# Layer 0 attention of a Flamingo-style block: probabilities formed with keys as rows

## The diff under test

In layer 0 the subtraction and the turned probabilities go. The first scores are kept for the row maxima alone. Per sequence (two units, index `q`) the maxima are split into an fp32r part and its remainder, turned by two transposes to 16 rows and copied to SBUF; the scores are formed a second time with keys as rows (the key block as weights, 256 query columns moving), and a product of the negated selector `nsel` with the turned maxima is added into the same sum. ScalarE applies exp from PSUM straight into `pex`, which moves against the values as weights of 32 columns each; the four head pairs write four strips of 32 partitions of one bank. The result is copied out, turned by two transposes and normalised. The double banks go, `ALONE` becomes 17, and later stages of a tile come two ticks later.

```diff
+CW = 32
-TWO = 12
-ALONE = 15
+ALONE = 17
...
+            def split_maximum(q):          # VectorE
+                a, src = A[0], mx[:, 2 * (q % 2):2 * (q % 2) + 2, :]
+                dve.wait_ge(a.max_done, 2 * (q + 1))
...
+                ops.tensor_copy(mxs[:, q % 2, :, 0, :], src).then_inc(a.mh_ready, 1)
+                dve.wait_ge(a.mh_ready, q + 1)
+                ops.tensor_tensor(mxs[:, q % 2, :, 1, :], src, mxs[:, q % 2, :, 0, :].bitcast(F32), ALU.subtract
+                                  ).then_inc(a.ml_ready, 1)
...
+            def exp_half(q, i):            # ScalarE
+                a = A[0]
+                act.wait_ge(a.st_done, 2 * q + i + 1)
+                if q >= 2:
+                    act.wait_ge(a.av_done, q - 1)
+                nc.scalar.activation(pex[:, q % 2, 2 * i:2 * i + 2, :], bank[TB[i]][:].rearrange("p (j c) -> p j c", j=2),
+                                     ACT.Exp, scale=a.scale).then_inc(a.p_ready, 1)
+            def mt_copy(q):
+                a = A[0]
+                act.wait_ge(a.mt_done, q + 1)
...
+                copy(mt[:, q % 2, :], bank[TB[0]][0:MR, 0:2 * P]).then_inc(a.mt_ready, 1)
+            def oc_copy(q):
+                a = A[0]
+                act.wait_ge(a.av_done, q + 1)
...
+                copy(oc[:], bank[VB][:, 0:2 * P]).then_inc(a.oc_ready, 1)
...
+            def turn_maximum(q):           # TensorE
+                a = A[0]
+                pe.wait_ge(a.ml_ready, q + 1)
+                if q:
+                    pe.wait_ge(a.p_ready, 2 * q - 1)
+                for i in range(2):
+                    done = nc.tensor.transpose(bank[TB[0]][0:MR, i * P:(i + 1) * P],
+                                               mxs[:, q % 2, i].rearrange("p r h -> p (r h)").bitcast(F32), ident[:])
+                done.then_inc(a.mt_done, 1)
+            def key_rows(q, i):
+                a, (t, b2) = A[0], divmod(q, 2)
+                pe.wait_ge(a.mt_ready, q + 1)
...
+                if i and q:
+                    pe.wait_ge(a.p_ready, 2 * q)
+                for j in (2 * i, 2 * i + 1):
+                    o, heads = bank[TB[i]][:, j % 2 * 2 * P:(j % 2 + 1) * 2 * P], slice(j * P, (j + 1) * P)
+                    rows = qt[:, t % 2, b2].rearrange("p g s -> p (g s)")
+                    for r in range(2):
+                        nc.tensor.matmul(o, kbd[:, t % RING, b2, r, heads], rows, start=(r == 0), stop=False)
+                    done = nc.tensor.matmul(o, nsel[:, heads], mt[:, q % 2, :], start=False, stop=True)
+                done.then_inc(a.st_done, 1)
+            def value_columns(q):
+                a = A[0]
...
+                    pe.wait_ge(a.y_done, q)
+                pe.wait_ge(a.p_ready, 2 * (q + 1))
+                for j in range(a.npair):
+                    done = nc.tensor.matmul(bank[VB][CW * j:CW * (j + 1), 0:2 * P], a.values_of(j, q),
+                                            pex[:, q % 2, j, :], start=True, stop=True)
+                done.then_inc(a.av_done, 1)
+            def turn_values(q):
+                a = A[0]
+                pe.wait_ge(a.oc_ready, q + 1)
+                for i in range(2):
+                    done = nc.tensor.transpose(bank[VB][:, (2 + i) * P:(3 + i) * P], oc[:, i * P:(i + 1) * P], ident[:])
+                done.then_inc(a.turned, 1)
...
             def tick0(n):                  # TensorE
...
-                if 0 <= n - 2 < a.total:
-                    values(a, n - 2)
-                if n < a.total:
-                    p_transposes(a, n)
+                if 0 <= i - 1 < 2 * TT:
+                    key_rows(i - 1, odd)
+                if not odd and 0 <= i - 2 < 2 * TT:
+                    value_columns(i - 2)
+                if odd and i < 2 * TT:
+                    turn_maximum(i)
+                if odd and 0 <= i - 2 < 2 * TT:
+                    turn_values(i - 2)
```

More of the change, by code:

```diff
@@ L39 @@
 VW = 72
+CW = 32
+DEN = 8
+MR = 16
 VPAD = 80
@@ L61 @@
 SB2 = 3
+TB = (PB, SB)
 BACK = ((2, 3, 2, 3), (2, 2, 3, 3))
-TWO = 12
 X_TWO = 2
-ALONE = 15
+ALONE = 17
 WARM = (12, 4, 6, 4)
 ZEROS = 10
-BESIDE = {0: (((0, 15),), ((0, 16),)), 1: (((0, 17),), ()), 2: (((0, 18),), ((0, 19),)), 3: (((0, 20),), ()),
[6 rows of a table removed]
+BESIDE = {0: (((0, 17),), ((0, 18),)), 1: (((0, 19),), ()), 2: (((0, 20),), ((0, 21),)), 3: (((0, 22),), ()),
[6 rows of a table added]
           20: (((1, 10),), ((1, 11),)), 21: (((1, 12),), ()), 22: (((1, 13),), ((1, 14),))}
@@ L228, in __init__ @@
         self.pts_ready = sem(n + "pts_ready")
+        self.max_done = sem(n + "max_done")
+        self.mh_ready = sem(n + "mh_ready")
+        self.ml_ready = sem(n + "ml_ready")
+        self.mt_done = sem(n + "mt_done")
+        self.mt_ready = sem(n + "mt_ready")
+        self.st_done = sem(n + "st_done")
         self.av_done = sem(n + "av_done")
+        self.oc_ready = sem(n + "oc_ready")
+        self.turned = sem(n + "turned")
         self.y_done = sem(n + "y_done")
@@ L248, in values_of, with columns, used @@
     def values_of(self, pair, b):
-        at = (pair * BATCH + b) * VW
-        return self.vbd[:, at:at + VW]
+        w = CW if self.layer == 0 else VW
+        at = (pair * BATCH + b) * w
+        return self.vbd[:, at:at + w]
+    def columns(self, e, start, n):
+        return self.vbd[64 * e:64 * e + 64, 0:4 * BATCH * CW].rearrange("p (j b w) -> p j b w", b=BATCH, w=CW)[
+            :, :, :, CW // 2 * e + start:CW // 2 * e + start + n]
+    @property
+    def used(self):
+        return self.st_done if self.layer == 0 else self.scored
     def diagonal(self, half, start, step, n):
@@ L262, in part, with s_bank @@
         return (u // 2, [u % 2]) if self.layer == 0 else (u, [0, 1])
[L264 to L285, removed]
+    def s_bank(self):
+        return SB2 if self.layer == 0 else SB
     def x_bank(self, t):
@@ L347, in build @@
 def build(nc, x_in, ctx_t, ctx_in, g_xattn, g_ffn, w0, s_gate, s_up, s_down, wc_t, bc, gate_t, w1, ident_in,
-          kmask0, kmask1, sel_in, wt_out, out):
+          kmask0, kmask1, sel_in, nsel_in, wt_out, out):
     with ExitStack() as stack:
@@ L356, in build @@
         kbd = sb("kbd", [P, RING, 2, 2, 512], F32R)
-        vbd0 = sb("vbd0", [P, 4 * BATCH * VW + VPAD])
+        vbd0 = sb("vbd0", [P, 4 * BATCH * CW + VPAD])
         vbd1 = sb("vbd1", [P, 2 * BATCH * VW + VPAD])
@@ L397, in build @@
         qt = sb("qt", [P, 2, 2, G, SEQ], F32R)
-        mx = sb("mx", [P, 2, 8])
+        mx = sb("mx", [P, 4, 8])
+        mxs = sb("mxs", [P, 2, 2, 2, 8], F32R)
+        mt = sb("mt", [MR, 2, 2 * P], F32R)
+        nsel = sb("nsel", [MR, 4 * P], F32R)
         dt_ = sb("dt_", [P, 2, 512])
         pt = sb("pt", [P, 2, 512])
-        pts = sb("pts", [P, 2, 4, P])
+        pex = sb("pex", [P, 2, 4, 2 * P])
+        pts = pex[:].rearrange("p s j c -> p (s j c)")[:, 0:8 * P].rearrange("p (s j c) -> p s j c", s=2, c=P)
+        oc = sb("oc", [P, 2 * P])
         rc = sb("rc", [P, 2, 16])
@@ L437, in build @@
         i_loaded = sem("i_loaded")
+        n_loaded = sem("n_loaded")
+        nsel_ready = sem("nsel_ready")
         g_loaded = sem("g_loaded")
@@ L467, in value_ones @@
             for e in range(2):
-                ops.memset(a.diagonal(slice(64 * e, 64 * e + 64), 64 + e, 2, 1), 1.0).then_inc(a.ones_ready, 1)
+                dst = a.columns(e, DEN, 1) if a.layer == 0 else a.diagonal(slice(64 * e, 64 * e + 64), 64 + e, 2, 1)
+                ops.memset(dst, 1.0).then_inc(a.ones_ready, 1)
                 eng.wait_ge(a.ones_ready, e + 1)
@@ L484, in _ @@
             sp.dma_start(x[:, 2:4, :], x_v[:, 2:4, :]).then_inc(x_loaded[1], 16)
+            sp.dma_start(ot[0:MR, 1, :], nsel_in).then_inc(n_loaded, 16)
             for half in range(2):
@@ L494, in move_keys @@
                 sp.wait_ge(kl_ready, 3)
-                sp.wait_ge(a.scored, a.units * (t - RING + 1))
+                sp.wait_ge(a.used, a.units * (t - RING + 1))
                 slot = (a.layer * TT + t) % RING
@@ L610, in key_part @@
                 elif old >= 0:
-                    pool.wait_ge(A[0].scored, A[0].units * (old + 1))
+                    pool.wait_ge(A[0].st_done, A[0].units * (old + 1))
                 keys(ops, a, t, r, a.k_ready)
@@ L632, in tick0 @@
                     key_part(a, t + 2, 1)
[L633 to L637, removed]
+                if u == 0 and 0 <= t - 2 < TT:
+                    pool.wait_ge(a.y_done, 2 * (t - 1))
+                    ops.tensor_tensor(x[:, t - 2, :], x[:, t - 2, :], yt[:, t % 2, :], ALU.add).then_inc(a.x_done, 1)
+                if u == 1 and 0 <= t - 2 < TT:
+                    power2(a, t - 2)
                 if u == 3 and t + 2 < TT:
@@ L672, in route_difference @@
                                   ).then_inc(R.d_ready, 1)
-            half = 4 * BATCH * VW // 2
+            half = 4 * BATCH * CW // 2
             ops.memset(vbd0[:, half:], 0.0).then_inc(v_zeroed[0], 1)
@@ L731, in value_half @@
```

(155 more changed lines are left out.)

10 lines of the change are left out of this document (6 added, 4 removed), and 12 rows, old and new, of the table BESIDE.

## The computation

```python
def _L0_xattn_ref(q, k, v):
    H, KV = (32, 8)                      # query heads, key heads; D = 8 features a head
    scale = math.sqrt(D)
    qh = q.reshape(B, S, KV, G, D).transpose(0, 2, 3, 1, 4)
    ...
    scores = jnp.einsum('bkgsd,bktd->bkgst', qh, kh) / scale
    weights = jax.nn.softmax(scores, axis=-1)
    out = jnp.einsum('bkgst,bktd->bkgsd', weights, vh)
    return out.transpose(0, 3, 1, 2, 4).reshape(B, S, E)
...
x = x + jnp.tanh(g_xattn[0]) * _L0_xattn_ref(_layernorm(x), ctx_512, ctx_512)
x = x + jnp.tanh(g_ffn[0]) * _L0_ffn_ref(_layernorm(x), ...)
x = x + jnp.tanh(g_xattn[1]) * _L1_xattn_ref(_layernorm(x), ctx_512, ctx_512, ...)
x = x + jnp.tanh(g_ffn[1]) * _L1_ffn_ref(_layernorm(x), ...)      # 32 experts, 8 chosen
```

## Where the time went without the edit

| what | value |
|---|---|
| median of the runs | 402.95 us |
| the profiled execution's own time | 403.13 us |
| its span in the trace | 401.0 us |
| PE (TensorE matmul) busy | 374.6 us, 93% of the span, 2252 instructions |
| PEld (TensorE weight load) busy | 326.1 us, 81% |
| DVE (VectorE) busy | 297.8 us, 74%, 600 instructions |
| ACT (ScalarE) busy | 230.4 us, 57%, 463 instructions |
| POOL (GpSimd) busy | 184.3 us, 46% |
| granted TensorE clock | 0.999 of full speed |
| chain of waits, share by engine | PE 52%, DVE 4%, ACT 1% |

### Profiler output for the unedited kernel

How to read it: one execution, slowest core, us unless ns; L and a number is a source line. 1 busy time by engine, 2 the same in 40 slices (tenths; PEclk the granted TensorE clock), 3 DMA queues, 4 the chain that set the end, 5 groups by cost and what they waited for, 6 DMA issues and landing times.

```text
span 401.0 us, 6954 instructions
## 1 busy us (share of the span) xinstructions
PE 374.6 (93%) x2252; PEld 326.1 (81%) x2252; DVE 297.8 (74%) x600; ACT 230.4 (57%) x463; POOL 184.3 (46%) x209
## 2 busy tenths in 40 slices
PE   6799899999989898989999999999999999999996
PEld 5588789999879887868788878888878888888885
DVE  6689688798878867787677767676876766666674
ACT  4789876567656453665656464544555455554531
POOL 5978454413654112567453254554434435353520
PEclk9999999999999999999999999999999999999999
DMA  5911101110001000233231313233233354333201
GB/s 129 269 34 53 51 13 50 52 47 0 2 4 25 16 13 2 78 101 104 94 105 52 108 43 103 67 112 110 78 99 134 106 164 131 112 119 124 87 1 52
DMA packets 22732, 30.51 MB, mean 76 GB/s; under 512 B 10985, under 2 KB 13801, under 8 KB 22697
## 3 DMA queue, kind: packets, MB, share of 16 engines
q1 hardware_dynamic: 22424, 29.81, 24.9%
q10 hardware_dynamic: 272, 0.26, 0.2%
HBM read 27.57 MB, written 1.18 MB: 72 GB/s over the span
## 4 chain that ended last, share of the span: by engine, by line
PE 52%; DVE 4%; issue 1%; ACT 1%; DVEq 0%; ACTq 0%
PE bank L1417 15%; PE bank L1419 15%; PE bank L1418 15%; PE bank L1314 1%; PE bank L1295 1%; PE bank L1337 1%; PE bank L1275 1%; DVE h_t L1120 1%; DVE t_t L1103 1%; PE bank L1507 1%; DVE t_t L1093 1%; DVE hl L1125 1%; DVE mx L993 0%; ACT wts L728 0%; ACT qt L728 0%
## 5 line engine op out<-in xcount | busy, mean ns | idle before, releaser
L618 POOL TENSOR_TENSOR wl<-wraw,wh 128x768 fp32r<-128x768 f32 x48 | 88.9, 1851 | 92.6 <-DVE hl L1125 92.6
L1417 PE MATMUL bank<-xh,wh 128*128 128x512 f32 (+1 forms) x280 | 105.5, 377 | 2.8 <-DVE t_t L1093 2.5
L1419 PE MATMUL bank<-xh,wl 128*128 128x512 f32 (+1 forms) x280 | 99.8, 356 | 0.0
L1418 PE MATMUL bank<-xl,wh 128*128 128x512 f32 (+1 forms) x280 | 99.7, 356 | 0.0
L728 ACT ACTIVATE hh<-h_t 128x512 fp32r<-128x512 f32 (+1 forms) x72 | 40.2, 559 | 79.0 <-DVE h_t L1120 69.1
L1125 DVE TENSOR_TENSOR hl<-h_t,hh 128x512 fp32r<-128x512 f32 (+1 forms) x72 | 46.8, 650 | 24.1 <-ACT hh L728 23.8
L1417 PEld LDWEIGHTS bank<-xh,wh 128*128 128x128 f32 x280 | 52.8, 188 | 10.9 <-issue 3.2
L1093 DVE SCALAR_TENSOR_TENSOR t_t<-s_t,bank 128x512 f32<-128x512 f32 (+1 forms) x72 | 42.9, 595 | 23.4 <-ACT s_t L872 23.1
L1419 PEld LDWEIGHTS bank<-xh,wl 128*128 128x128 f32 x280 | 52.7, 188 | 7.8
L1418 PEld LDWEIGHTS bank<-xl,wh 128*128 128x128 f32 x280 | 52.9, 189 | 6.8
L1417 PE MATMUL bank<-hh,wh 128*128 128x512 f32 (+1 forms) x140 | 50.1, 358 | 1.4 <-DVE hl L1125 1.4
(11 more groups left out here) (122 smaller groups left out, 577.1 us busy)
## 6 DMA issues: line engine op xcount, KB each, us to landing
wraw<-w SPq DMA_DIRECT2D x54, 384.0 KB, 3.1
msk<-wt_out SPq DMA_DIRECT2D x14, 256.0 KB
kbd<-khl SPq DMA_DIRECT2D x80, 8.0 KB
kbd<-khl SPq DMA_DIRECT2D x40, 16.0 KB
x<-x_in SPq DMA_DIRECT2D x2, 256.0 KB, 3.6
ctx_v<-ctx_in SPq DMA_DIRECT2D x2, 256.0 KB, 6.5
x<-x_in SPq DMA_DIRECT2D x1, 512.0 KB, 5.9
out<-x SPq DMA_DIRECT2D x4, 128.0 KB, 3.2
```

Of the source, the lines that this page charges most:

```text
L618: ops.tensor_tensor(wl[:, slot, :], src, wh[:, slot, :].bitcast(F32), ALU.subtract).then_inc(F.w_split, 1)
L1417: nc.tensor.matmul(o, wh[:, slot, w_sl], rh, start=first, stop=False, skip_group_check=reopened)
L1418: nc.tensor.matmul(o, wh[:, slot, w_sl], rl, start=False, stop=False, skip_group_check=reopened)
L1419: return nc.tensor.matmul(o, wl[:, slot, w_sl], rh, start=False, stop=stop, skip_group_check=reopened)
```

## On the chip

Run time went up by 5.3%.

The changed kernel takes 424.56 us (median; 421.85 to 427.01) against 403.02 us before (402.93 to 403.15): 1.0533 times as long, 95% interval 1.0468 to 1.0597. The range of the prediction ended at 410. The spread of the changed kernel goes with its clock: the run of 421.85 us had a mean granted TensorE clock of 0.996, that of 427.01 us one of 0.974.

The account below looks back on a forecast made before the run. TensorE was taken to bound layer 0: 3.95 us per sequence before, 3.25 to 4.6 after, -11 to +10 us over sixteen. Giving back about 5 us of the 11 for waits, it predicted 397.5 us, between 392 and 410.

Parts of the forecast that it names:

- The rival that TensorE has more columns to move: Rival explanation of the slowdown, set before the follow-up runs: padding the maxima's products changes nothing, 420 to 427 us.
- The step that failed: Second scores in layer 0: twelve fp32r products of 256 columns starting 0.12 us apart, 1.4 us per sequence.
- The other side of the sum: TensorE per sequence before the change: scores 0.9, transposes 0.95, value instructions about 2.1, together 3.95 us.
- the forecast gain: TensorE over sixteen sequences: up to 0.7 us less each, 11 us in all, if the strips overlap.
- The strips: Value products after the change: eight cost 0.45 us if four 32-column strips run side by side; chance 0.65.
- The way that was named as the strongest to a slower kernel: Four value products run one after the other: about 413 us, or 409 with few added waits; slower had chance 0.35.
- Waits: Longer chain from maxima to exp, single score banks, two more ticks alone: about 5 us of the 11 given back.
- VectorE: Loses two subtractions of about 0.69 us per sequence for two small operations, so it does not become the limit.

## Looking back

### Why the prediction was wrong

**The main cause is the height of one product.** The maxima are added by products that contract over 16 rows, 64 of them, each between products that contract over 128. TensorE does not overlap across such a change: the three products of a head pair take up to 0.74 us in the changed kernel, and 0.36 us once the 16 rows are padded with zeros to 128. With that padding alone the kernel takes 410.0 us instead of 424.6, so 14.5 of the 21.5 us are settled by that run; with the 16-row products placed two by two, half the changes, it takes 414.2 us. The rival that TensorE has more columns to move falls: padding changes no column. The Trainium skill, TensorEngine Tiling (Array Packing), section Tiling Modes, says that changing the mode of tiling, not just the tile, drains TensorE. The 0.74 against 0.36 us fit that if a product over 16 rows runs in a mode of its own, which no run shows by itself; the change to strips of 32 columns, a mode in the same list, costs only some 0.09 us here. The prediction read the same section for its parallel tiles only.

**The step that failed.** The prediction counted the second scores as twelve fp32r products of 256 columns that start 0.12 us apart, 1.4 us a sequence. The changed kernel shows 2.8 us (1.42 and 1.38 for the halves). With the 16 rows padded to 128 the 1.4 us nearly hold: 0.71 and 0.85 us for the halves, 1.56 us, with the change to the 32-column strips behind the second. The pace of 0.12 us came from a run of products of one height, and four of the twelve are of another.

**The other side of the sum was too large too.** The prediction put the kernel before at 3.95 us of TensorE per sequence, with eight value instructions in 1.09 us, "at the pace of their weight loads", and 0.48 us for four transposes. The timeline between starts gives 0.84 and 0.36 us, and 3.48 us a sequence, although the scores, counted at 0.9 us, take 1.08: the busy time of a group of loads is not its pace. Elsewhere in the same trace two score products and eight value instructions start at 80.13 us and the transposes behind them at 81.43, so they take 1.30 us, where the prices of the prediction make about 1.5. So 0.47 us times 16, 7.5 us of the forecast gain, was never there. With the padding the sequence takes 3.61 us: the value products fall from 1.68 to 0.57 us and the transposes from 0.72 to 0.36, 1.47 us together, and the second scores, at 1.56 us, eat it.

**The strips were right.** The prediction gave 0.65 to the four strips of value products running side by side, 0.45 us against 1.8 one after another. Eight instructions take 0.57 us (33.64 to 34.21 us). The Trainium skill's section named above lists four tiles of 128x32 that work in parallel; this trace agrees. The way that was named as the strongest to a slower kernel, strips one behind another, did not happen, though the kernel became slower. It was also added up wrong: 403 us, 10 for the products and the same 5 for waits make 418 us, not 413.

**Waits: clock instead of idle time.** The prediction gave back 5 us for waits: the longer chain, the single banks and the two added ticks alone. TensorE's idle time (span less busy time) did not grow: it is 25.1 us, against 26.4 before. What was lost behind a wait is clock, and that its amount is near 5 us is luck. The wait that brought this is for keys: their slots are freed by the second scores, the moves start 3.8 us later, TensorE stands still for 1.9 us and then runs at the lower clock for some 10 us. The mean clock is 0.987, by estimate 5.5 us of 422.5. A fourth slot alone takes the kernel from 424.6 to 418.5 us, with a mean clock of 0.996. The two causes don't add: padding and fourth slot together give 409.8 us, since a faster TensorE catches up with a queue that needs about 12 us per tile.

**What stays open.** Padding without any key moves gives 405.6 us, against 402.7 us for the kernel before without them. TensorE's idle time is alike in these two (26.2 and 25.8 us), so little of the 2.9 us between them is waiting. Two candidates are left. A sequence is still 0.13 us longer, 2.1 us over sixteen, worked out from one sequence of each trace; and the mean granted clock is 0.990 against 1.000, by estimate 4.0 us of 404. Together they are more than the 2.9 us, and no run separates them, nor what the two added ticks alone hold.

**VectorE** did get lighter, 297.8 to 286.1 us, but TensorE was the busier engine before (93% of the span) and after (94%), and no run shows that the relief bought time.

### What to carry to other kernels

A small product between large ones is priced by its neighbours: before adding one with few rows, pad it to the height around it, or put such products next to each other. Take the cost of pipelined instructions from the distance between starts in a stretch without waits, on both sides of the sum, not from busy time divided by count. When a buffer is released by a later stage than before, follow the queue that refills it: here one that just kept pace became a wait as soon as it started later or its reader got faster.

### What the runs showed of the hardware

- A product over 16 rows between products over 128 rows takes 0.31 us to the next start, with the same 256 columns that take 0.12 us at 128 rows, and it starts 0.33 to 0.43 us after the start of a pair of products over 128 rows that takes 0.24 us otherwise: up to 0.38 us for going there and back. Its weight load starts only with it (both at 32.59 us); padded to 128 rows, the load starts 0.12 us ahead of its product (27.23 and 27.35 us).
- Going from 128-column products to the 32-column strips costs far less: 0.21 us from the last product to the first strip in the padded kernel (29.37 to 29.58 us) where 0.12 is the pace, some 0.09 us.
- After 1.9 us in which TensorE had nothing to do, the granted clock was at 0.50, 1.2 GHz, from about 53 to 63 us while TensorE was busy without a gap, and then back at 1.00. By the granted clock of the stretches (0.71, 0.50 for 8 us, 0.73) an estimated 5 us were lost behind a wait of 1.9 us. Not every such wait had this: an earlier one of the same length in the same execution, up to 15.8 us, left the granted clock at 1.00 until 30 us, while in the padded kernel without key moves the same wait, up to 15.6 us, was followed by 0.77, 0.50 and 0.88 in the stretches of 2 us from 16 to 22 us.
